# First expert stage: gates of the routed experts two to seven by broadcast transfers in place of spreading matmuls

## The edit

PE spreads the gates of expert 1 alone (two matmuls). For experts 2 to 7 the gates go through a DRAM scratch, as in the second mixture: at the start of `main` PE collects the eight rows into bank 7 by two matmuls; ACT copies them to SBUF in the third step of the first body; SP, between the loads of experts 1 and 2, waits for that, stores two halves of 16 KB, waits for them, and issues twelve broadcasts of one 2 KB row to 128 partitions (256 KB each) into free slots of `work`. `scale_input` takes its gate from there, so that both operands lie in SBUF where one lay in bank 0. DVE's and SP's loops become written-out code.

```diff
--- before.py
+++ after.py
@@ -171,6 +171,7 @@
         rw = lambda h: rexp(h, 0)
         mix_w = lambda s, g: work[:, 13 * HN + (3 * s + g) * D:13 * HN + (3 * s + g + 1) * D]
 
+        gate0 = lambda e, h: slot((7 + 2 * (e - 2) + h) if e < 6 else (17, 4)[h] if e == 6 else 15 + h)
         GATED_BY_PE = 2
         gate_t = slot(3)[0:T + NE1, :]
         gate_rows = lambda e, h: arena[:, (2 * e + h) * HN:(2 * e + h + 1) * HN]
@@ -257,6 +258,9 @@
             "copied", "back", "x")} for k in range(2)]
         stored, m_gt, m_gtp, g_stored = sem("stored"), sem("m_gt"), sem("m_gtp"), sem("g_stored")
         gates_dram = nc.dram_tensor("gates_by_expert", (NE1, NT * P), F32, kind="Internal").ap()
+        gates0_dram = nc.dram_tensor("gates_by_expert0", (NE0, NT * P), F32, kind="Internal").ap()
+        m_gt0, m_gtp0, g0_stored = sem("m_gt0"), sem("m_gtp0"), sem("g0_stored")
+        g0_loaded = [sem(f"g0_loaded{e}") for e in range(NE0)]
         g_loaded = [sem(f"g_loaded{i}") for i in range(NE1 // 4)]
         NF0, NF1 = FF0 // P, FF1 // P
 
@@ -340,9 +344,18 @@
                     sp.dma_start(blocks(mat[T * s + 24:T * s + 26, a:a + w])[:, 2 * pr:2 * pr + 2, to],
                                  bias[r:r + 2, b:b + 2, 64 * j:64 * j + T]).then_inc(strips_loaded, 16)
             m, w = moe[0], d["w0"]
-            with sp.Fori(1, NE0) as e:
-                sp.wait_ge(m["wsplit"], WCH0 * e)
-                sp.dma_start(wraw[:, 0:W0C], w[bass.ds(e, 1), :, :].rearrange("e p n -> p (e n)")).then_inc(m["wload"], 16)
+            for k in range(1, NE0):
+                sp.wait_ge(m["wsplit"], WCH0 * k)
+                sp.dma_start(wraw[:, 0:W0C], w[k]).then_inc(m["wload"], 16)
+                if k == 1:
+                    sp.wait_ge(m_gt0, 1)
+                    for h in range(2):
+                        sp.dma_start(gates0_dram[:, h * HN:(h + 1) * HN], gate_t[T * h:T * h + NE0, :]).then_inc(g0_stored, 16)
+                    sp.wait_ge(g0_stored, 32)
+                    for e in range(2, NE0):
+                        for h in range(2):
+                            sp.dma_start(gate0(e, h), gates0_dram[e:e + 1, h * HN:(h + 1) * HN].to_broadcast([P, HN]))\
+                                .then_inc(g0_loaded[e], 16)
 
             def gates(e):
                 if e == 9:
@@ -508,8 +521,8 @@
                     expert, un = 2 * i + q // (2 * NF0), q // NF0
                     if h == 0 and f == 0:
                         pe.wait_ge(m["wsplit"], WCH0 * (expert + 1))
-                    if f == 1 and not (last and q > len(STEPS0) - NF0) and not (shared and h == 0):
-                        spread(2 * i + (un + 1) // 2, un + 1, None if shared else 4 * i + un - 1)
+                    if f == 1 and isinstance(i, int) and i == 0 and un in (1, 2):
+                        spread(1, un + 1, None if shared else 1)
 
                     gate(i, q)
                     if shared:
@@ -523,6 +536,8 @@
                     k, h, f = STEPS0[q]
                     opens = isinstance(i, int) and i == 0 and q in (0, NF0)
                     pe.wait_ge(m["prod"], len(STEPS0) * i + q + 1 + FREE0["prod"])
+                    if opens and q == NF0:
+                        pe.wait_ge(m_gt0, 1)
                     c = slice(2 * FF0 + f * P, 2 * FF0 + (f + 1) * P)
                     mm3(acc[h], wh[k][:, c], wl[k][:, c], ph[q % 2][:, :], pl[q % 2][:, :], opens, whole)\
                         .then_inc(m["down"], 1)
@@ -556,6 +571,9 @@
 
                 def main():
                     pe.wait_ge(m_g3, 2)
+                    for h in range(2):
+                        pe.matmul(bank[7][T * h:T * h + NE0, :], selb[:, 0:NE0], g3b[:, h * HN:(h + 1) * HN],
+                                  start=True, stop=True).then_inc(m_gtp0, 1)
                     pe.wait_ge(y_lo2, 1)
                     bodies(pe, NE0 // 2, body, 1)
                     turn_back(m, 1)
@@ -1034,6 +1052,9 @@
                     if last and q == len(STEPS0) - 1:
                         act.preload_act_table_set(LN_EXP)
                     act.activation(ph[q % 2][:, :], UP0[q % 4], ACT.Copy).then_inc(m["hi"], 1)
+                    if peeled and q == 2:
+                        act.wait_ge(m_gtp0, 2)
+                        act.activation(gate_t[0:T + NE0, :], bank[7][0:T + NE0, :], ACT.Copy).then_inc(m_gt0, 1)
                     if last and q == len(STEPS0) - NF0:
                         copy_sum(m, 0)
 
@@ -1585,8 +1606,14 @@
             step(dve.tensor_tensor(gp[:, :, 1:NE0], gp[:, :, 1:NE0], over_experts(gs1, NE0 - 1), ALU.mult))
 
             def scale_input(un, g):
-                dve.wait_ge(m["gbc"], g + 1)
-                dve.tensor_tensor(GBC0, GBC0, yt(un % 2), ALU.mult).then_inc(m["xcm"], 1)
+                expert, h = g // 2 + 1, un % 2
+                if expert == 1:
+                    dve.wait_ge(m["gbc"], g + 1)
+                    gate = GBC0
+                else:
+                    dve.wait_ge(g0_loaded[expert], 32)
+                    gate = gate0(expert, h)
+                dve.tensor_tensor(GBC0, gate, yt(h), ALU.mult).then_inc(m["xcm"], 1)
 
             def input_lo(un, g):
 
@@ -1626,7 +1653,8 @@
                         next_input(i, q + 1, last)
 
             routing_parts(NE0, 0, lambda: gated(0, 0))
-            bodies(dve, NE0 // 2, body0, 1)
+            for i in range(NE0 // 2):
+                body0(i, i == NE0 // 2 - 1)
             var = [0, 0]
             for h in range(2):
                 add_experts(m, h)
```

## The computation

```python
def _swiglu(flat, gate_w, up_w, down_w):
    g = flat @ gate_w.T
    up = flat @ up_w.T
    return jax.nn.silu(g) * up @ down_w.T
out = _swiglu(flat, shared_gate, shared_up, shared_down)   # 1024 x 128, hidden width 512
...                                                        # softmax, the two largest of 7, normalised
combine = ...                                              # 1024 x 7: the gates, zero for experts not chosen
for e in range(7):
    routed = routed + combine[:, e:e+1] * _swiglu(flat, routed_gate[e], routed_up[e], routed_down[e])
```

## Baseline

| | us |
|---|---|
| median of 3 runs | 527.65 |
| lowest, highest | 523.69, 529.27 |
| profiled execution | 524.89 |
| its span, first to last instruction | 523.1 |
| mean granted TensorE clock over the span | 0.961 of full |

### Its profile

One profiled execution on the slowest core, in us unless ns is written; L12 is line 12 of the kernel. 1 busy time (PEld: TensorE's weight loads), 2 busy tenths in 40 slices (PEclk: granted clock), 3 DMA queues, 4 the chain that ended last, 5 costly groups with the idle time before them and its releaser, 6 DMA issues.

```text
span 523.1 us, 8828 instructions
## 1 busy us (share of the span) xinstructions
PE 450.4 (86%) x2925; PEld 329.8 (63%) x2942; DVE 413.4 (79%) x1002; ACT 311.1 (59%) x583; POOL 117.8 (23%) x116
## 2 busy tenths in 40 slices
PE   4676698999999999876778779999777889999996
PEld 3342354777777777543344657788676547888884
DVE  4369968677777777588886996889987788999996
ACT  4236026567766776532324298999863248888884
POOL 2003001022212220037000134444420022322220
PEclk9969789999999999999799999999998999999999
DMA  8971000111011100000001000000000107455101
GB/s 275 404 217 64 0 2 1 61 60 57 6 60 60 60 1 0 1 2 1 1 1 41 3 1 2 1 3 2 1 2 1 41 5 282 128 166 162 68 0 42
DMA packets 11096, 29.86 MB, mean 57 GB/s; under 512 B 2528, under 2 KB 4752, under 8 KB 11056
## 3 DMA queue, kind: packets, MB, share of 16 engines
q1 hardware_dynamic: 11056, 29.35, 16.6%
HBM read 28.76 MB, written 0.59 MB: 56 GB/s over the span
## 4 chain that ended last, share of the span: by engine, by line
PE 57%; DVE 24%; ACT 7%; issue 6%; DMA 3%; SPq 2%; DVEq 0%; ACTq 0%
PE pair L394 13%; PE pair L395 12%; PE pair L396 12%; DMA arena<-in_zT 3%; PE pair L802 2%; PE pair L781 2%; DVE st L1359 2%; DVE arena L1727 2%; PE pair L807 2%; DVE Y L1382 1%; PE pair L474 1%; PE turn L388 1%; PE turn L394 1%; PE pair L435 1%; DVE Y2b L1382 1%
## 5 line engine op out<-in xcount | busy, mean ns | idle before, releaser
L394 PE MATMUL pair<-yTh,wh 128*128 128x512 f32 x134 | 56.7, 423 | 3.3 <-ACT work L1012 3.2
L1242 POOL TENSOR_TENSOR wl<-wraw,wh 128x512 fp32r<-128x512 f32 x24 | 31.1, 1298 | 113.2 <-ACT wh L945 113.2
L395 PE MATMUL pair<-yTl,wh 128*128 128x512 f32 x134 | 53.0, 396 | 0.0
L396 PE MATMUL pair<-yTh,wl 128*128 128x512 f32 x134 | 52.8, 394 | 0.0
L1603 DVE TENSOR_TENSOR pair<-work,pair 128x512 f32<-128x512 f32 x48 | 33.3, 694 | 24.3 <-PE pair L396 21.1
L474 PE MATMUL pair<-g3b,zerob 128*128 128x512 bf16 x163 | 44.3, 412 | 8.6 <-POOL selb L1220 6.9
L1012 ACT ACTIVATE work<-pair 128x512 f32<-128x512 f32 x64 | 38.4, 599 | 14.4 <-PE pair L396 13.8
L1183 ACT ACTIVATE pair<-pair,vec 128x512 f32<-128x512 f32 x56 | 37.2, 664 | 11.8 <-PE pair L396 10.8
L1833 DVE TENSOR_TENSOR pair<-pair,arena 128x512 f32<-128x512 f32 x56 | 39.2, 700 | 5.6 <-ACT pair L1183 1.3
L1036 ACT ACTIVATE ph<-pair 128x512 fp32r<-128x512 f32 x48 | 28.8, 600 | 22.9 <-DVE pair L1603 22.9
L394 PE MATMUL pair<-ph,wh 128*128 128x512 f32 x96 | 38.6, 402 | 2.6 <-DVE pl L1623 2.6
(11 more groups left out here) (294 smaller groups left out, 1167.3 us busy)
## 6 DMA issues: line engine op xcount, KB each, us to landing
arena<-gates_by_expert SPq DMA_DIRECT2D x14, 512.0 KB, 6.1
wraw<-in_w SPq DMA_DIRECT2D x8, 768.0 KB, 4.3
arena<-in_zT SPq DMA_DIRECT2D x8, 514.0 KB, 10.0
wraw<-in_w SPq DMA_DIRECT2D x7, 512.0 KB, 3.3
arena<-in_z SPq DMA_DIRECT2D x6, 512.0 KB, 12.3
mat<-in_mat SPq DMA_DIRECT2D x1, 768.0 KB, 15.8
mat<-in_mat SPq DMA_DIRECT2D x48, 2.0 KB
row<-in_row SPq DMA_DIRECT2D x1, 576.0 KB, 16.0
```

Of the source, the lines that this page charges most:

```text
L394: pe.matmul(out, ah, bh, start=start, stop=False)
L395: pe.matmul(out, ah, bl, start=False, stop=False)
L396: return pe.matmul(out, al, bh, start=False, stop=stop)
L1242: pool.tensor_tensor(wl[k][:, cols], wraw[:, cols], wh[k][:, cols].bitcast(F32), ALU.subtract)\
```

## Forecast, written ahead of the run

PE, without idle time from 115 to 213 us, was taken as the bound. Twelve spreads removed (-2.77 us) plus two collecting matmuls (+0.2), other additions 0, made -2.6 us: 525.1 us, about 0.5% faster, range 520.5 to 529.

## Timing with the edit

New time over old: 0.9947, so faster.

The kernel after took 522.6 us (median of 20 runs, 519.93 to 525.53), and the kernel before, in the same comparison, 525.45 us (20 runs, 522.57 to 530.45): a ratio of 0.9947, 95% interval [0.9923, 0.9970]. The prediction was 0.5% faster, and the median lies in its range (520.5 to 529 us).

The account below looks back on a forecast made before the run.

Parts of the forecast that it names:

- Twelve spreads: First expert stage, PE saturated: removing twelve spreads of one matmul each, 0.231 us apiece, saves 2.77 us.
- the first one: Spread near 108.4 us, before PE's 0.32 us wait for `pl`: counted as saved too; otherwise the saving is 2.54 us.
- Two collecting matmuls: PE at the stage's start, where it waits anyway: they add 0.2 us, bounds 0 and 0.46.
- DVE's wait at that product: PE's 0.23 us idle time at 87.01, waiting for DVE: would take up part of the collecting matmuls' cost.
- ACT's copy: First body's third step: the 0.594 us copy fits in ACT's 1.02 us idle time before 88.71, costing 0.
- The load of expert 2: On SP behind twelve broadcasts: lands at 103.3, ACT wants it at 104.84; cost 0, bounds 0 and 0.9 us.
- DVE's lock: Six scalings beside POOL, both operands in SBUF: each ends 0.42 us later, covered, so 0; without cover 2.5 us.
- The sum: Whole kernel: -2.77 + 0.2 = -2.6 us, between -2.77 and -1.2, giving 525.1 us from the base of 527.65.
- Rivals 1 to 3: Expert 2's load late (8%); DVE's delays beside POOL uncovered, 527.6 us (7%); removed matmuls not the bound, 527.65 us (7%).
- The first: Expert 2's load lands late behind slow broadcasts and ACT stands still: at 200 GB/s 530.5 us; chance 8%.
- a kernel 1% slower: Slower by over 1% was said to need expert 2's late load at under about 160 GB/s, or bad luck: 5%.

Follow-up runs that it names:

- experiment 1: Kernel after with an unused matmul of the same size at each of the twelve removed spreads: stage 138.78 us, ratio 1.0025 to the kernel before.
- experiment 4: Kernel after with a second, unused scaling behind each of the twelve: stage 137.69 us; with ACT's weight chunks also one step earlier, 135.96 us.
- experiment 5a: Kernel after with each broadcast doubled into an unused DRAM scratch, the load of expert 2 behind them all: stage 149.76 us.
- experiment 3: Kernel after with ACT's weight chunks one step earlier outside the first body, so POOL's split no longer meets the scalings: stage 135.92 us.
- experiment 2: Kernel after with the twelve spreads and scalings from PSUM put back, additions kept but unread: stage 138.73 us, ratio 0.9963 to the kernel before.
- experiment 6: Kernel after with ACT's copy of the scaled input ahead of the silu in the first body: stage 134.22 us, ratio 0.9882 to the kernel before.

## Looking back

### Why the prediction was right

- **Twelve spreads, 2.77 us.** Right, the first one included: the stage is 2.82 us shorter, 12 x 0.231 = 2.77, and experiment 1 gives all of it back. That PE bounds the stretch was the step on which all else rested; experiment 1 shows it, and experiment 4 shows that the count of weight loads, which the prediction used, is the sign to read it from.
- **Two collecting matmuls, 0.2 us.** Over-sized: 0.00. The way to the second down product is 3.62 us with and without them. DVE's wait at that product, which the prediction named as a partial cover, is 0.23 us in both profiles.
- **ACT's copy, 0.** Right. It lies at 85.27, in the idle time that was named.
- **The load of expert 2, 0.** Right in the outcome, with some luck. The margin was 1.0 us (101.6 against 102.57) where the prediction had 1.5 (103.3 against 104.84), and in other profiles with the same transfers it was anything between 1.0 us and nothing. Issue took longer than counted (6.25 against 5.3 us), and from the first broadcast to the landing it took 13.9 us (87.68 to 101.6) and not 12.8 (90.5 to 103.3). The price of a miss was under-sized: it counted the delay alone, and in experiment 5a the lower clock behind PE's wait added 2.9 us.
- **DVE's lock, 0.** Right in the size of the delay (1.08 and 0.69 us, as told), in the slack that is left (0.42 us against 0.38), and in the cover, which experiments 3 and 4 show from both sides. The Trainium skill, "SBUF — State Buffer", section "Who interferes with whom", has a DVE instruction with two SBUF inputs contend with a GpSimd instruction that reads SBUF. The trace agrees that there is a delay, and the runs add that it cost nothing here.
- **The sum.** It was -2.6, and -2.8 in the stage: the 0.2 of the collecting matmuls. The absolute time was off by the base alone. That the whole program showed nearly the same 2.85 us is in part luck: measured again the change gave 0.9968 and not 0.9947, and experiment 2, whose stage is that of the kernel before, gave 0.9963.

Rivals 1 to 3 did not occur. The first came nearest: at most 1.0 us before ACT wanted the weights, and with twice the broadcasts 13.84 us behind it. One sum of the prediction is wrong: by its own numbers a kernel 1% slower needs a landing at 105.6 + 2.6 + 5.3 = 113.5, and that is 3.93 / (113.5 - 91.5) = 179 GB/s, not 160.

### What to carry to other kernels

Where one engine is saturated, a removed instruction is worth its own time; judge saturation by the number of instructions in the stretch, for short waits leave no gap in the busy time. Transfers put into a queue delay the load that stands behind them, in when it is issued and in how long it takes to land, so find out when each following load is wanted. A long wait can cost more than its own length, when the clock falls meanwhile (2.9 us more in experiment 5a). And read a change of 0.5% from the length of the stage that was changed, since the other stages move the total by more than that.

### What the runs showed that was not expected

**The unchanged rest varies more than the gain.** The stage repeats to 0.05 us where it should be the same (135.92, 135.94, 135.92 and 135.96 us in four profiles), but the span behind it ran from 301.0 us (before) to 305.6 (experiment 3). The stretch from 30 to 60 us behind the stage, PE alone, in the kernel before:

```profile
252.13:282.13 30.00, 22.71 (x248) 0.97 0.06 19
```

in the kernel after:

```profile
247.03:277.03 30.00, 24.75 (x239) 0.88 0.06 19
```

and in experiment 3:

```profile
248.81:278.81 30.00, 24.44 (x228) 0.79 0.06 19
```

About the same part of the program ran at a mean granted clock of 0.97, 0.88 and 0.79, so part of this stretch was at the lower level of 1.2 GHz, and fewer matmuls were done in 30 us. Whether this makes up the whole difference is not shown, and what lets the clock fall more in one execution than in another was not tried.

**A wait costs more than the idle time beside it.** In experiment 6 waits shown as 0.91 us gave back 1.59, that is 0.23 us more for each of the three. Rows account for it: the matmul before a wait is recorded for 0.16 us beyond its spacing, and the first one behind it takes 0.50 us instead of 0.40, together 0.26.
